# Order of the jobs within one step of a fused convolution, expert and state-space kernel

## The diff under test

The order of every step's list: first `core`, now without the scan, then `spread`, the early jobs, a new part `scan` (DVE only), and the late jobs. No instruction is added or taken away.

```diff
-    for t in range(TICKS_N):
+    put(TICKS_N - 1, "M", "core_tail")
+    out = []
+    for t, (a, b) in enumerate(zip(early, late)):
         step = divmod(t, S)
-        early[t].append(("M", "core", *step))
-        late[t].append(("M", "spread", *step))
-    put(TICKS_N - 1, "M", "core_tail")
-    return [a + b for a, b in zip(early, late)]
+        out.append([("M", "core", *step), ("M", "spread", *step), *a, ("M", "scan", *step), *b])
+    return out
...
                 dve.tensor_tensor(st, dtx[:, k % 2, :n], pB[:, :n], ALU.mult).then_inc(sems["dBu_done"], 1)
                 if t:
                     product(a, t - 1)
+
+            def scan(body, a, k, s):
+                n, t = cols(k)[-1], S * k + s
+                st = state[:, t % NST, :n]
                 dve.wait_ge(*nth("decay_done", a, t + 1))
                 dve.wait_ge(*nth("dBu_done", a, t + 1))
                 dve.tensor_tensor_scan(out=st, data0=dA[:, s, :n], data1=st, initial=0.0, op0=ALU.mult,
```

More of the change, by code:

```diff
@@ L1095, in _ @@
                          expert_weigh=expert_weigh, y_t=y_t, pre_gate=pre_gate, pre_split=pre_split,
-                         pre_parts=pre_parts, core=core, core_tail=core_tail, post_gate=post_gate)
+                         pre_parts=pre_parts, core=core, scan=scan, core_tail=core_tail, post_gate=post_gate)
             iterations(dve, lambda body: run_jobs(body, parts))
```

## The computation

```python
x = x + conv3x3(ln_c(x)) + bias
t = x;  y = ln_t(t)                       # 8 experts, top 2 by softmax
t = t + (y + sum_e w[:, e] * (gelu(y @ W1[e] + b1[e]) @ W2[e] + b2[e]))
x = t
# state-space block over the 56 rows, D = 128 channels, 16 states s
xc, z = split(ln_c(x) @ W_in.T);  xc = silu(conv1d(xc))
dt_in, B, C = split(xc @ W_xproj.T);  dt = softplus(dt_in @ W_dt.T + b_dt)
h[s] = exp(dt * A[s]) * h[s] + (dt * xc) * B[s]      # scan over rows
y = sum_s h[s] * C[s] + xc * D_skip
x = x + rms(y * silu(z) @ W_out.T)
t = x;  y = ln_t(t)
x = t + (y + second expert layer(y))      # 8 narrower experts, top 2
```

## Where the time went without the edit

| | |
|---|---|
| time, median of 3 runs | 15877.17 us (15869.46 to 15899.44) |
| profiled execution: its time, its span | 15868.98 us, 15867.2 us |
| DVE busy | 13029.2 us, 82% |
| PE busy | 10196.6 us, 64% |
| POOL busy | 8824.1 us, 56% |
| ACT busy | 8220.3 us, 52% |
| mean granted TensorE clock | 0.747 |
| chain that ended last | PE 36%, DVE 33%, issue 16%, ACT 5%, POOL 3% |

### One profiled run, no edit

The page is one execution under the profiler, slowest core; times in us unless marked ns, Lnnn a source line. Parts: engine busy times, 40 slices in busy tenths (PEclk is TensorE's granted clock), DMA queues, the critical chain, the costliest instruction groups (busy, mean ns, idle before and its releaser), DMA issues.

```text
span 15867.2 us, 174657 instructions
## 1 busy us (share of the span) xinstructions
PE 10196.6 (64%) x37575; PEld 3906.5 (25%) x37575; DVE 13029.2 (82%) x20284; ACT 8220.3 (52%) x15156; POOL 8824.1 (56%) x5792
## 2 busy tenths in 40 slices
PE   5666666666666666666666666666666666666665
PEld 1222222222222222222222222222222222222222
DVE  4888888888888888888888888888888888888886
ACT  3555545555455555555554555545555555555453
POOL 2655555555565555555555655556555555555564
PEclk7777777777777777777777777777777777777776
DMA  0000000000000000000000000000000000000000
GB/s 10 1 1 5 5 5 5 5 1 5 5 5 5 1 5 5 5 5 2 4 5 5 5 5 1 5 5 5 5 1 5 5 5 5 1 5 5 5 3 5
DMA packets 216621, 66.61 MB, mean 4 GB/s; under 512 B 214160, under 2 KB 215360, under 8 KB 215360
## 3 DMA queue, kind: packets, MB, share of 16 engines
q1 hardware_dynamic: 215360, 52.98, 1.8%
HBM read 27.27 MB, written 25.69 MB: 3 GB/s over the span
## 4 chain that ended last, share of the span: by engine, by line
PE 36%; DVE 33%; issue 16%; ACT 5%; POOL 3%; DVEq 1%; ACTq 0%; POOLq 0%; SPq 0%; DMA 0%
DVE state L1079 8%; PE pH L1217 7%; PE pY L1249 7%; DVE state L1074 6%; DVE hid L1017 4%; PE pC L1293 3%; PE pB L1293 3%; PE pM L1284 3%; PE pY L1171 2%; ACT hid L724 2%; PE pW L1231 2%; DVE state L1059 2%; PE pM L1190 2%; POOL ysum L599 1%; DVE ysum L1089 1%
## 5 line engine op out<-in xcount | busy, mean ns | idle before, releaser
L599 POOL TENSOR_TENSOR ysum<-ysum,state 128x448 f32<-128x448 f32 (+1 forms) x3584 | 5363.1, 1496 | 4728.3 <-DVE state L1059 4698.4
L1079 DVE TENSOR_TENSOR_SCAN state<-dA,state 128x448 f32<-128x448 f32 (+1 forms) x4096 | 4707.6, 1149 | 3.4
L1074 DVE TENSOR_TENSOR state<-dtx,pB 128x448 f32<-128x448 f32 (+1 forms) x4096 | 2268.5, 554 | 1014.7 <-PE pB L1293 987.8
L1017 DVE TENSOR_TENSOR hid<-hid,pW 128x448 f32<-128x448 f32 (+1 forms) x3072 | 1693.7, 551 | 1393.2 <-PE pW L1231 759.7
L796 ACT ACTIVATE dA<-dt,A 128x440 f32<-128x440 f32 (+1 forms) x4096 | 2155.3, 604 | 1009.5 <-POOL dt L580 1007.3
L1293 PE MATMUL pB<-bc,pickm 128*128 128x448 bf16 (+1 forms) x4096 | 1662.6, 406 | 1509.7 <-DVE state L1074 1349.9
L1059 DVE TENSOR_TENSOR state<-state,pC 128x448 f32<-128x448 f32 (+1 forms) x4096 | 2270.3, 554 | 1.2
L724 ACT ACTIVATE hid<-pH,hbias_f 128x336 f32<-128x336 f32 (+1 forms) x2048 | 1089.1, 583 | 1453.4 <-PE pH L1217 1448.9
L1293 PE MATMUL pC<-bc,pickm 128*128 128x448 bf16 (+1 forms) x4096 | 1673.6, 409 | 144.4 <-DVE state L1059 100.6
L1231 PE MATMUL pW<-wT_f,pick 128*128 128x336 bf16 (+1 forms) x2048 | 780.8, 381 | 930.3 <-DVE hid L1017 871.1
L1217 PE MATMUL pH<-dual_f,win_f 64*128 64x448 f32 (+1 forms) x4096 | 1156.5, 647 | 210.0 <-ACT hid L724 208.9
(11 more groups left out here) (201 smaller groups left out, 16296.7 us busy)
## 6 DMA issues: line engine op xcount, KB each, us to landing
xin<-in_x_dram SPq DMA_DIRECT2D x128, 196.0 KB
out_dram<-x SPq DMA_DIRECT2D x128, 196.0 KB
win_f<-in_L_ffn_W_dram SPq DMA_DIRECT2D x2, 256.0 KB
win_b<-in_L_ffn_w_dram SPq DMA_DIRECT2D x2, 128.0 KB
wout_f<-in_L_ffn_W_dram SPq DMA_DIRECT2D x1, 256.0 KB
cw<-in_L_conv_kernel_dram SPq DMA_DIRECT2D x3, 48.0 KB
wout_b<-in_L_ffn_w_dram SPq DMA_DIRECT2D x2, 64.0 KB
ex<-in_L_ffn_b_dram SPq DMA_DIRECT2D x6, 2.0 KB
```

Source lines behind the costliest of these rows:

```text
L599: TT(ysum[:, k % 2, :n], before, state[:, t % NST, :n], ALU.add).then_inc(sems["acc_done"], 1)
L1017: dve.tensor_tensor(hid[:, slot, :n], hid[:, slot, :n], pW[:, :n], ALU.mult).then_inc(sems["weighed"], 1)
L1074: dve.tensor_tensor(st, dtx[:, k % 2, :n], pB[:, :n], ALU.mult).then_inc(sems["dBu_done"], 1)
L1079: dve.tensor_tensor_scan(out=st, data0=dA[:, s, :n], data1=st, initial=0.0, op0=ALU.mult, op1=ALU.add).then_inc(sems["scan_done"], 1)
```

## Timing with the edit

New time over old: 1.0523, so slower.

The changed kernel takes 16710.48 us (median of 4 runs, 16676.13 to 16748.3) against 15877.69 us (median of 4, one more than in the table before): the ratio is 1.0523, 95% interval 1.0496 to 1.055, so it is 5.2% slower, +833 us. The profiled execution spans 16725.7 us, 858.5 us more than before; the mean granted TensorE clock is 0.73 instead of 0.747.

The account below looks back on a forecast made before the run. The prediction took DVE as nearest to a bound, busy 13029.2 of 15867.2 us and waiting for PE. Its terms: 15877 - 740 - 260 + 740 = about 15620 us, range 15150 to 16150.

Parts of the forecast that it names:

- the wait for the broadcast of B: DVE's wait for PE's broadcast, 987.8 us in 494 waits: issuing it before the jobs takes three quarters away, -740 us.
- moving the weighing: In DVE's step, the weighing goes behind both products, 0.83 us later, hiding about a fifth of the router-weight wait: -260 us.
- the lost lead: PE no longer runs ahead of DVE; 1344 places (late weighings, transposes, heavy steps) at an estimated 0.55 us: +740 us.
- the work stays the same: Across the kernel, the change acts only through DVE's waits for PE; no us given for the work itself.
- The strongest way to a slower time: Lost lead costs 1.3 us a place, ACT also behind later expert_in: 16620 us; chance of slower by over 0.2%: 0.36.

## Afterwards

### Why the prediction was wrong

The forecast was 15620 us, a gain of 257; measured were 16710 us, a loss of 833. The main cause is that TensorE lost its lead over VectorE: in the changed kernel it may begin a step's jobs only after VectorE has done both products of that step. Putting TensorE's early jobs (the first half of each step's list) back ahead of the two broadcasts of B and C, and nothing else, brought 700 of the 833 us back (16710 to 16010 us). With it the same matmuls were busy 656 us less, at a mean granted clock of 0.76 instead of 0.73; how much of the 700 us is theirs was not measured by itself. The second cause, not foreseen, is that the scan now begins beside GpSimd's add; delaying the add behind the scan, and nothing else, brought 210 us back (16500 us). Both together gave 15719 us, 1% under the kernel before and 0.7% under that kernel with its add delayed too (15829 us).

- **That the wait for the broadcast of B would lose three quarters, 740 us.** Right in kind: it fell from 987.8 to 432.7 us, 555 us. The product with B, which waits for one short matmul, was freed from the long jobs ahead of it. With the early jobs put back ahead of the broadcasts and the add delayed it still fell, to 361 us, so this gain did not need TensorE's late start.
- **That moving the weighing (VectorE multiplies an expert's hidden values by its router weights) behind the products would hide a fifth of its wait for the router weights, 260 us.** Wrong in sign: the wait rose from 1315 to 1639 us. The step looked at VectorE's side alone, 0.83 us later in its step, and not at the router-weight matmul, which had moved back too, behind the same two products. With VectorE's order changed alone, and TensorE's jobs left ahead of the broadcasts, this wait fell to 132 us; there VectorE waited 2609.5 us for B instead, and the time was 17148 us.
- **That the lost lead would cost 740 us (1344 places at an estimated 0.55 us).** The mechanism was right and its size was the term that failed. The kernel's lists hold 16 late weighings, 12 transposes and 16 heavy steps an image, 44 places and not 42, which would add only 35 us. The lead had been counted at 42 places an image, where VectorE wants a result in the same step or a heavy job is in the way. It acts far more widely: TensorE's waits for VectorE ahead of the broadcast of B went from 776 to 2446, and from 1349.9 to 4125.9 us, in 4096 steps. (Not all of that wait is loss: with the early jobs put back it was still 3491.3 us.) How much depends on the lead was shown by taking it from the kernel before with one wait for VectorE's product at the head of each TensorE step: 19416 us, +3547, though VectorE's old order makes that wait a harder one than the change did. TensorE's new order with VectorE's old one took 18566 us, with 3884 us of waits for router weights. VectorE's new order gives most of that back; in it the products that release TensorE come first. What is left can be read off: with the add delayed, where VectorE's busy time is nearly that of before (13085 against 13029 us), its idle time was 3413 us against 2838. As the wait for B was 603 us shorter there, the other waits were 575 + 603 = 1178 us longer, against the 740 of the forecast, and the 260 hoped for from the weighings were not there either.
- **That the work stays the same and only the waits change.** This step missed the rest. The instructions are the same, but the scans took 5456 us instead of 4708, and all of that growth is in scans that began beside GpSimd's add of the products: 1648 of 4096 instead of 142. The add starts when the product with C is done. Before, the scan had been issued straight behind the product and began ahead of the add; with a weighing in between, the add is first and a scan of 448 columns takes 1.91 us instead of 1.08. The Trainium skill, "SBUF — State Buffer", section "Who interferes with whom", has it that between GpSimd and a DVE instruction with two SBUF inputs the one issued first blocks the other. The trace agrees, with those two durations.
- **The strongest way to a slower time.** It was the lost lead at 1.3 us a place, giving 16620 us, near what was measured. The nearness is partly luck: that sum still had 260 us of gain from the weighings, which became a loss, and nothing for the longer scans. It stood outside the range, which ended at 16150, and was given too small a chance.

The longer scans explain most of the *busy* time that VectorE gained (+646 us), and yet not most of the slowdown. With the scans 644 us shorter VectorE waited longer for TensorE, and the time fell only 210 us. With part of the lead back the same delay of the add was worth 291 us.

Not settled: what giving back the late jobs' lead as well would bring with the broadcasts still early. Both broadcasts have one bank each, so B of the next step cannot be issued before VectorE has read this one's; a second bank was not tried.

### What to carry to other kernels

Where engines run fixed lists and meet at semaphores, the place of a *wait* in an engine's list can matter more than the place of the work: a short job that waits for another engine, put at the head, takes away that engine's run-ahead for everything behind it. Try such a job at several places of the list. Here, with VectorE's new order, the broadcasts at the head of TensorE's step gave 16710 us, at its end 17148, and between the two halves 16010. Why the middle is best was not tested apart; the early jobs can run ahead there, and B still comes early. Before moving an instruction between two others, look at what a third engine starts at that moment: a gap between a product and its scan let GpSimd in. And a rise in busy time is a cause only in so far as the time falls when it is taken away.

### What the runs showed of the hardware

- A scan of 128x448 f32 with both inputs in SBUF takes 1.08 us with GpSimd idle, and took 1.91 us when GpSimd's 128x448 add had begun 0.18 us earlier; the 336-column scan takes 0.85 us alone, and its median was 1.32 us in the changed kernel when it began beside a GpSimd operation.
- It costs GpSimd too, in the other order: the mean of its adds was 1496 ns in the kernel before, where the scan is usually first, 1270 ns in the changed kernel, and 1072 ns there with each add held back until the scan was done. (GpSimd's spans in a profile are rough.)
- With one wait more at the head of each TensorE step the mean granted clock was 0.673 instead of 0.747, and the same 37575 matmuls were busy 11300.6 us instead of 10196.6. So a wait that starves TensorE can make its own jobs longer as well.
- The length of TensorE's idle time alone does not tell the clock: it stood 5671 us at a mean clock of 0.747 in the kernel before, and 5673 us at 0.763 in the changed kernel with the early jobs put back and the add delayed.
